# A graph network's third layer: the end of the attention cut into groups of four tiles, and interleaved with the first round of weighted sums

### What does this kernel compute?

```python
# N = 6250 nodes, E = 100000 edges sorted by dst, 128 features, 4 heads of 32
# layer 2
h = (x @ W).reshape(n, 4, 32)
e = leaky_relu((h*att_src).sum(-1)[src] + (h*att_dst).sum(-1)[dst], 0.2)
p = exp(e - segment_max(e, dst)[dst]);  z = segment_sum(p, dst)
out = segment_sum(h[src] * (p / (z[dst] + 1e-16))[:, :, None], dst).reshape(n, 128)
out = out + gat_bias + x @ skip_W + skip_b
y = layernorm(out) * ln_g + ln_b
x = layernorm(x + y)
# layer 3, three times (W1, W2, W3; relu after the first two)
xw = h @ W
h = segment_sum(xw[row] * (dinv[row] * ew * dinv[col])[:, None], col) + b
x = layernorm(x + h)
```

### Which lines change?

- `SkipAhead` (new) runs inside the attention pass, one quad per batch of edges: TensorE transposes the quad of x, ScalarE copies it, TensorE multiplies it with skip_W and adds both biases by one-row products, ScalarE keeps the result in memory on chip; then VectorE adds ln_b to x.
- The end gathers and their weighting leave the attention block for the next one. `SkipTail` is rewritten: per quad it compares the maxima (`compare`, for two quads at a time), makes weights with the division folded in (`weigh`), joins ends, own sums and the kept skip product (`join`), takes both norms by `bn_stats`/`bn_aggr` (`lay_on`), scales by ScalarE (`norm`), multiplies with W1 on TensorE (`turn`, `multiply`) and writes the rows by ScalarE (`take`). TensorE does this between the steps of round 0 (`first_round`).
- The factor products go from round 0 to round 1, whose small products begin 20 steps later (`LAG`).

```diff
+END_QUADS = 5
+JOINED = [range(0, 1)] + [range(g, min(g + 2, QUADS)) for g in range(1, QUADS, 2)]
+LAG = 20
...
     def pe(self, pe):
         for r in range(len(ROUNDS)):
...
-            for s in range(TILES):
+            if r == 0 and self.tail:
+                self.tail.first_round(pe, self)
+            for s in range(TILES if r or not self.tail else 0):
                 self.step(pe, r, s)
-                if s % 5 == 4 and s // 5 < parts:
-                    other.net(pe, before, s // 5)
-                if self.first and r == 0 and s % 3 == 2 and s // 3 < QUADS:
-                    self.spread_factors(pe, s // 3)
+                at, beyond = divmod(s - self.lag(r), 5)
+                if beyond == 4 and 0 <= at < parts:
+                    other.net(pe, before, at)
+                if self.first and r == 1 and s < QUADS:
+                    self.spread_factors(pe, s)
...
+class SkipAhead:
...
+    def pe(self, pe):
...
+        for g in range(QUADS):
+            if g:
+                pe.wait_ge(m.s_skip_copied.sem, m.s_skip_copied.at(g))
+            for n, t in enumerate(tiles_of(g)):
+                up = nc.tensor.transpose(m.psum[:, 4, n * P:(n + 1) * P], m.x[:, t, :], m.identity[:, :])
+            m.s_skip_turned.up(up)
...
+            for n, t in enumerate(tiles_of(g)):
+                nc.tensor.matmul(out[:, n, :], self.turned[:, n * P:(n + 1) * P], self.skip[:, 0, :], start=True, stop=False)
+                for bias in self.biases:
+                    mm = nc.tensor.matmul(out[:, n, :], m.ones[0:1, :], bias[0:1, :], start=False, stop=bias is self.biases[-1])
+            m.s_skip_product.up(mm)
...
 class SkipTail:
...
+    def join(self, dve, c, k, g):
...
+        c.start(nc.vector.tensor_tensor(ends, ends, over_heads(m.node_a[:, t, 0:H]), ALU.mult))
+        c.link(nc.vector.tensor_tensor(own, own, over_heads(m.node_b[:, t, 0:H]), ALU.mult))
+        m.s_end_used.up(nc.vector.tensor_tensor(own, own, ends, ALU.add))
+        dve.wait_ge(m.s_end_used.sem, m.s_end_used.at(g + 1))
+        by_head = value.rearrange("p t (h c) -> p t h c", h=H)
+        c.link(nc.vector.tensor_tensor(by_head, by_head, own, ALU.add))
+        stats, pairs, _, _ = self.scratch(g, 0)
+        self.statistics(dve, c, value, stats, pairs)
...
+    def lay_on(self, dve, c, g):
...
+        for at in range(t.stop - t.start):
+            c.start(nc.vector.scalar_tensor_tensor(value[:, at, :], value[:, at, :], pairs[:, at, 0:1], self.gain, ALU.subtract, ALU.mult))
+        self.invert(dve, c, g, 0)
+        for at in range(t.stop - t.start):
+            c.start(nc.vector.scalar_tensor_tensor(x[:, at, :], value[:, at, :], root[:, at:at + 1], x[:, at, :], ALU.mult, ALU.add))
+        c.wait()
...
+        stats, pairs, _, _ = self.scratch(g, 1)
+        self.statistics(dve, c, x, stats, pairs)
...
+    def act(self, act):
+        self.weights(act, 0)
+        for g in range(QUADS):
+            self.deviation(act, g, 0)
+            if g >= 2:
+                self.norm(act, g - 1)
+            self.deviation(act, g, 1)
+            if g >= 2:
+                self.take(act, g - 1)
+            if g in (0, QUADS - 1):
+                self.norm(act, g)
+                self.take(act, g)
+            if self.asked_after(g) is not None:
+                self.weights(act, self.asked_after(g))
...
+    def first_round(self, pe, sums):
+        self.turn(pe, 0)
+        self.multiply(pe, 0)
         for g in range(QUADS):
...
+            for n, s in enumerate(tiles_of(g)):
+                if n == 2:
+                    self.turn(pe, g + 1)
+                sums.step(pe, 0, s)
+                if n == 2:
+                    self.multiply(pe, g + 1)
```

More of the change, by code:

```diff
@@ L305, in __init__ @@
         self.s_shifted = signal("s_shifted")
+        self.s_offset = signal("s_offset")
+        self.s_skip_turned = signal("s_skip_turned")
+        self.s_skip_copied = signal("s_skip_copied")
+        self.s_skip_product = signal("s_skip_product")
+        self.s_skip_kept = signal("s_skip_kept")
+        self.s_lifted = signal("s_lifted")
+        self.s_end_used = signal("s_end_used")
+        self.s_joined = signal("s_joined")
+        self.s_stats = signal("s_stats")
+        self.s_var = signal("s_var")
+        self.s_root = signal("s_root")
+        self.s_row_turned = signal("s_row_turned")
+        self.s_row_copied = signal("s_row_copied")
+        self.s_row_product = signal("s_row_product")
+        self.s_row = signal("s_row")
     def next_pass(self):
@@ L327, in own, with skipped, ends_of @@
         return self.acc_flat[:, 0:TILES * width].rearrange("p (t w) -> p t w", w=width)
+    def skipped(self, width):
+        at = TILES * width
+        return self.big[:, at:at + TILES * D].rearrange("p (t d) -> p t d", d=D)
+    def ends_of(self, quads, width):
+        size = QUAD * width
+        begin = (SLOTS + 1) * SLOT
+        assert begin + END_QUADS * size <= GB
+        at = begin + ((quads[0] - 1) % (END_QUADS - 1) if quads[0] else END_QUADS - 1) * size
+        tiles = sum(len(tiles_of(g)) for g in quads)
+        return self.gb[:, at:at + tiles * width].rearrange("p (t w) -> p t w", w=width)
 def over_tiles(ap, width, tiles=TILES):
@@ L372, in end_gathers @@
         pool.wait_ge(stored.sem, stored.at(16 * len(range(batches)[b::BUFS])))
-    m.s_fix_row.up(nc.gpsimd.indirect_dma_start(
+    m.s_fix_row.up(m.nc.gpsimd.indirect_dma_start(
         m.fix[:, 0:width], None, runs, bass.IndirectOffsetOnAxis(ap=m.first_end[:, :], axis=0)), 16)
+def end_gathers(m, pool, runs, width):
+    nc = m.nc
     pool.wait_ge(m.s_fix_stored.sem, m.s_fix_stored.at(16))
@@ L656, with __init__ @@
 class PlaneSums:
-    def __init__(self, m, n, source, blocks, layers, weight, width, target, bias=None, relu=False, factors=None, first=False, after=None, result=None, rows=None, begun=None):
+    def __init__(self, m, n, source, blocks, layers, weight, width, target, bias=None, relu=False, factors=None, first=False, after=None, result=None, tail=None):
         self.m, self.n, self.source, self.blocks = m, n, source, blocks
@@ L668, in __init__ @@
         self.after, self.result = after, result
-        self.begin = {signal: after.begin.get(signal, signal.base) + n for signal, n in after.counts().items()} if after else dict(begun or {})
-        self.rows = rows
+        self.begin = {signal: after.begin.get(signal, signal.base) + n for signal, n in after.counts().items()} if after else {}
+        self.tail = tail
         self.parts = len(layers) + 1
@@ L700, in bank, with lag @@
         return 3 * (r % 2) + i
+    def lag(self, r):
+        return LAG if self.first and r == 1 else 0
     def product_of(self, g, n):
@@ L742, in step @@
             pe.wait_ge(m.s_drained.sem, self.at(m.s_drained, 0))
[L743 to L746, removed]
+        if r == 0 and self.tail:
+            pe.wait_ge(m.s_row.sem, m.s_row.at(s + 1))
         if r == 0 and self.after:
@@ L850, in spread_factors @@
         nodes = len(tiles_of(g)) * P
-        m.s_factors.up(m.nc.tensor.matmul(m.psum[:, 4 + g % 2, 0:nodes], m.ones[:, :], m.hidden[:, g % 2, 0:nodes], start=True, stop=True))
+        m.s_factors.up(m.nc.tensor.matmul(m.psum[:, 6 + g % 2, 0:nodes], m.ones[:, :], m.hidden[:, g % 2, 0:nodes], start=True, stop=True))
     def pe(self, pe):
@@ L875, in act @@
         m, nc = self.m, self.m.nc
[L876 to L880, removed]
         act.wait_ge(m.s_used.sem, self.at(m.s_used, TILES))
@@ L885, in act @@
         m.s_fix_ready.up(nc.scalar.copy(m.fix[:, 0:self.blocks * P], m.psum[:, 6, 0:self.blocks * P]))
+        if self.first:
+            for g in range(QUADS):
+                t = tiles_of(g)
+                act.wait_ge(m.s_factors.sem, self.at(m.s_factors, g + 1))
+                m.s_factors_copied.up(nc.scalar.copy(self.factors[:, t[0] * P:(t[-1] + 1) * P], m.psum[:, 6 + g % 2, 0:len(t) * P]))
         for r in range(len(ROUNDS)):
@@ L1199, in net_before @@
     before, old = (sums, r - 1) if r else (sums.after, len(ROUNDS) - 1)
-    if s % 5 != 4 or before is None or s // 5 >= len(quads_of(old)) * before.parts:
+    at, beyond = divmod(s - sums.lag(r), 5)
+    if beyond != 4 or before is None or not 0 <= at < len(quads_of(old)) * before.parts:
         return None
-    return before, dict(layers)[before], old, s // 5
+    return before, dict(layers)[before], old, at
 def count_layers(*layers):
@@ L1318, in take @@
                     sums.normalize(dve, g, tiles)
-            tail.dve(dve)
-            for n in range(AHEAD):
-                first.add_own(dve, n)
+            tail.dve(dve, first)
             for g in range(2):
@@ L1327, in _ @@
                     ahead, _, r1, s1 = steps[p + AHEAD]
-                    if ahead.is_own(r1 * TILES + s1):
+                    if ahead.is_own(r1 * TILES + s1) and not (ahead is first and r1 == 0):
                         ahead.add_own(dve, r1 * TILES + s1)
```

(85 more changed lines are left out.)

168 lines of the change are left out of this document (164 added, 4 removed).

### Where does the old version spend its time?

One profiled execution on the slowest core, in us unless ns is written; L12 is line 12 of the kernel. 1 busy time (PEld: TensorE's weight loads), 2 busy tenths in 40 slices (PEclk: granted clock), 3 DMA queues, 4 the chain that ended last, 5 costly groups with the idle time before them and its releaser, 6 DMA issues. The chain is left out here.

```text
span 7088.1 us, 38690 instructions
## 1 busy us (share of the span) xinstructions
PE 3209.9 (45%) x11661; PEld 2004.2 (28%) x11661; DVE 3016.5 (43%) x5694; ACT 1786.0 (25%) x1871; POOL 3469.4 (49%) x3338
## 2 busy tenths in 40 slices
PE   3000000000000079999999500000015999999999
PEld 2000000000000067777778400000013444544544
DVE  5565565555546723345667344444445000000111
ACT  1233333100000056666667322222210000000000
POOL 3677777677667755556767277777730000000000
PEclk8555555555555589999999755555557999999999
DMA  3365555208960056433358333333323888888887
GB/s 108 132 208 175 191 170 191 96 0 304 373 248 0 0 185 208 147 106 111 112 170 255 113 99 110 107 98 107 98 69 116 286 294 294 287 294 294 293 299 261
DMA packets 502441, 1242.14 MB, mean 175 GB/s; under 512 B 114227, under 2 KB 162841, under 8 KB 493273
## 3 DMA queue, kind: packets, MB, share of 16 engines
q1 hardware_dynamic: 382408, 1114.01, 46.0%
q0 software_dynamic: 119824, 125.65, 7.6%
HBM read 861.79 MB, written 377.50 MB: 175 GB/s over the span
## 5 line engine op out<-in xcount | busy, mean ns | idle before, releaser
L361 POOL DMA_INDIRECT gb<-rows,src x1564 | 1590.9, 1017 | 675.7 <-issue 545.9
L756 PE MATMUL psum<-gb,big 128*128 128x512 f32 (+1 forms) x3822 | 1579.3, 568 | 3.0 <-DVE gb L780 2.0
L595 POOL DMA_INDIRECT plane<-total,cell x782 | 846.6, 1083 | 543.9 <-DVE gb L576 187.5
L1110 ACT CAST strips<-gb 128x1024 fp32r<-128x1024 f16 (+1 forms) x764 | 805.9, 1077 | 1056.2 <-DMA gb<-plane 907.9
L1828 PE MATMUL psum<-identity,end_top 128*8 128x128 f32 (+1 forms) x2 | 0.7, 374 | 2278.1 <-issue 1173.8
L595 POOL DMA_INDIRECT plane<-begun,cell x782 | 819.3, 1048 | 323.8 <-issue 235.5
L1093 PE MATMUL psum<-strips,high 128*128 128x512 f32 (+1 forms) x1274 | 398.1, 400 | 1246.1 <-issue 1234.7
L756 PEld LDWEIGHTS psum<-gb,big 128*128 128x128 f32 x3822 | 691.5, 190 | 770.9 <-issue 770.9
L558 DVE SCALAR_TENSOR_TENSOR psum<-gb,psum 128x782 f32<-128x782 f32 (+31 forms) x782 | 490.3, 684 | 401.4 <-remote 235.6
L1828 PEld LDWEIGHTS psum<-identity,end_top 128*8 128x8 f32 (+1 forms) x2 | 0.2, 82 | 2278.8 <-issue 1174.2
L1812 ACT COPY gb<-turned 128x1632 f32<-128x1632 f32 (+3 forms) x138 | 450.6, 3266 | 727.8 <-DVE turned L1901 507.3
(11 more groups left out here) (305 smaller groups left out, 3776.8 us busy)
## 6 DMA issues: line engine op xcount, KB each, us to landing
gb<-plane SPq DMA_DIRECT2D x588, 512.0 KB, 4.4
gb<-plane SPq DMA_DIRECT2D x294, 576.0 KB, 4.8
plane<-turned SPq DMA_DIRECT2D x49, 3200.0 KB
gb<-plane SPq DMA_DIRECT2D x588, 256.0 KB
gb<-plane SPq DMA_DIRECT2D x294, 288.0 KB
plane<-turned SPq DMA_DIRECT2D x49, 1600.0 KB
runs<-gb SPq DMA_DIRECT2D x33, 1748.0 KB
runs<-gb SPq DMA_DIRECT2D x33, 1610.0 KB
```

The source lines that it names most:

```text
L361: m.s_rows[b % BUFS].up(nc.gpsimd.indirect_dma_start(m.batch(b, columns, row)[:, j, 0:width], None, table, bass.IndirectOffsetOnAxis(ap=m. ...
L595: done.up(m.nc.gpsimd.indirect_dma_start(plane, bass.IndirectOffsetOnAxis(ap=m.cell[:, r:r + 1], axis=0), total[:, r:r + 1], None), 16)
L756: mm = nc.tensor.matmul(m.psum[:, self.bank(r, 0, i), 0:nodes], rows, slot[:, a:a + nodes], start=(s == 0), stop=False)
L1110: m.s_strip_act.up(nc.scalar.copy(out, landed))
```

### How long did it take before?

| what | value |
|---|---|
| device time, median of 3 | 6791.23 us (6787.08 to 6792.89) |
| the profiled execution's span | 7088.1 us |
| PE busy | 3209.9 us, 45% |
| DVE (VectorE) busy | 3016.5 us, 43% |
| ACT (ScalarE) busy | 1786.0 us, 25% |
| POOL (GpSimd) busy | 3469.4 us, 49% |

### What did the forecast say?

VectorE was to pace round 0 at 11.4 us a group, 140 us, plus 12 and 20 us: 172 instead of 327 us, 155 us earlier. Less 12.3 and some 15 us given back, net near 127 us: 6664 us, range 6635 to 6700.

### What happened to the run time?

Run time went down by 2.3%.

| what | before | after |
|---|---|---|
| device time, median of 4 | 6792.06 us (6787.08 to 6793.98) | 6635.22 us (6629.53 to 6637.22) |
| the profiled execution's span | 7088.1 us | 6632.3 us |
| PE busy | 3209.9 us, 45% | 3276.9 us, 49% |
| DVE busy | 3016.5 us, 43% | 2949.8 us, 44% |
| ACT busy | 1786.0 us, 25% | 1846.1 us, 28% |

The ratio is 0.9769, with a 95% interval of 0.9757 to 0.9781: 156.8 us less. The profiled execution of before was long somewhere ahead of the change. A second profile of the same kernel, taken later, has a span of 6791.6 us, and the stretch of the change is as long in it as in the first, within 2 us. So stretches are compared here, not spans.

A forecast was written before the change was run, and what follows sets the result against it.

The forecast's parts named there:

- The main cause, overlap: From first end gather to round 0's fix: gathers, vector arithmetic, row products and steps overlap in 13 groups; 155 us earlier.
- Factor products that left round 0: Factor products moved from round 0 to round 1: 12.3 us given back, not counted in round 0.
- the skip product costs nothing inside the attention pass: Attention pass: GpSimd sets the pace, so the skip products put there should cost nothing.
- the size of VectorE's work per group: Round 0: 10.4 us of vector operations and about 1 us of waits, so VectorE paces at 11.4 us a group.
- TensorE's own 9.5 us: Round 0, per group: four steps at 1.94 us, 7.8 us, and eight 128-wide products at 0.22 us, about 9.5 us.
- 12 and 20 us: Around VectorE's 140 us: about 12 us ahead for first gathers and strips, about 20 us behind for last rows and steps.
- 15 us kept back for a low clock and slow gathers: Given back: some 15 us for a low TensorE clock and GpSimd's slower gathers beside a busy VectorE.
- The way to a slower kernel that the forecast named: Round 0: groups wait in turn for engines without overlap, 24 us each, 341 us instead of 327, about 6818 us; slower 0.03.

### Why was the prediction right in direction and 29 us too high?

The forecast was 6664 us in a range of 6635 to 6700; 6635.2 us was measured, for a kernel that had taken 6792.1 us. That is 0.2 us inside the range, less than the spread of the changed kernel's own runs (6629.5 to 6637.2 us): that the range held is luck.

The main cause, overlap, was right. From the first end gather to the end of round 0 it took 326.7 us and takes 156.9 us, because gathers, vector tail, row products and sum steps now run beside each other by groups of four tiles. With the rows made first and the steps run behind them the kernel took 6708.7 us, so that this overlap alone is 73.5 us of the 156.8 us. Factor products that left round 0 are 10.5 us (the forecast took their busy time, 12.3 us), and came back in round 1 as 10.6 us. Of the other 86 us some 6 are the four steps of group 0 that run ahead, some 18 are row products made beside vector work, and some 60 are cheaper vector arithmetic together with vector work during the gathers. VectorE is busy 47 us less (111.8 us instead of 158.8 us); beyond that bound the shares of the 60 us were not measured apart.

That the skip product costs nothing inside the attention pass was right. With TensorE's and ScalarE's part of it left out the kernel took 6637.8 us, no less.

The step that failed is the size of VectorE's work per group, and with it the engine that paces. The forecast counted 10.4 us of operations and 1 us of waits, 11.4 us a group, against 9.5 us for TensorE. VectorE in the changed kernel, most of a group in its timeline (start us, us, engine, line, operation, tiles, shapes, count):

```profile
4968.92 1.13 DVE L2322 SCALAR_TENSOR_TENSOR big<-big,turned,r_L_gnn_ln_g 128x128 f32<-128x128 f32 x4
4969.97 0.17 DVE L2286 RECIPROCAL turned<-turned 128x4 f32<-128x4 f32 x1
4970.17 1.14 DVE L2325 SCALAR_TENSOR_TENSOR x<-big,turned,x 128x128 f32<-128x128 f32 x4
4971.35 0.87 DVE L2264 BATCH_NORM_STATS2 turned<-x 128x6 f32<-128x128 f32 x4
4972.25 0.38 DVE L2267 BATCH_NORM_AGGREGATE turned<-turned 128x2 f32<-128x6 f32 x4
```

Independent operations issued back to back overlap: four statistics take 0.87 us though one lasts 0.281 us, and four aggregations 0.38 us though one lasts 0.158 us. The eight statistics and eight scalings of a group cost 4.0 us instead of the 4.6 us counted, and the eight aggregations 0.8 us instead of eight times 0.2 us. VectorE is busy 18.14 of 20 us between 4985 and 5005 us, 8.4 us a group. TensorE paces instead: the transposes of every second group start at 4962.50, 4981.12, 4999.75 and 5018.35 us, 9.3 us a group, so TensorE's own 9.5 us was nearly right.

Runs confirm it. With two vector products a group left out (17 us in all) a group still took 9.3 us, and the kernel 6632.1 us. With 10.6 us of matmuls left out it took 8.8 us, and the kernel 6628.0 us: VectorE then hardly waits, so 8.8 us, not 11.4 us, is what a group costs where VectorE paces. With 10.6 us of vector work added a group took 9.6 us.

Over 12.25 groups the error of 2.1 us (11.4 instead of 9.3) is 26 us, nearly all of the 29 us. The terms around it nearly cancel. Ahead of the first step, and until the last, 12 and 20 us were counted and 15 us kept back for a low clock and slow gathers, 47 us in all. Measured were 26.3 us up to the first step and, what is left of the 156.9 us after 114 us for 12.25 groups at 9.3 us, another 16.5 us, 43 us in all. The 16.5 us are mainly TensorE's 13.6 us of idle time ahead of group 1 and its first step after each pause, which took about 1.6 us more, at the lower clock. A third of that idle time comes from the order of ScalarE's work: it makes the exponentials for groups 1 and 2 only behind group 0's row product, while VectorE waits 7.2 us; with the exponentials put first TensorE idled 9.0 us. Making group 1's rows earlier as well did not remove the rest: the wait went to group 2. The gathers were no slower than before (1022 ns on average against 1052 ns). That the forecast's spare 15 us was of the right size for other reasons is chance.

For the table loads between exponential and root, 13 of 1.28 us on ScalarE, nothing was counted. In steady state they cost TensorE next to nothing, though they stand in ScalarE's chain that ends ahead of every second group: from the row product at 4974.18 us by scaling, load, exponentials, load, root and scaling to the transposes at 4981.12 us, for which TensorE was idle 0.23 us. The Trainium skill, ScalarE: Activation LUTs, section "What ACT_TABLE_LOAD costs", gives about 1283 ns a load; the trace agrees, with 1283 ns. The section adds about 1380 ns for a drain at each switch; here the exponentials start at 4924.45 us, 1.31 us after the scaling ahead of the load ended (4923.14 us), so this trace shows no such drain.

The way to a slower kernel that the forecast named, 24 us a group with no overlap, did not occur. In the code ScalarE makes the rows of a group behind the norms of the next; whether that order alone prevents it no run tested.

### What carries over to other kernels?

Where stages of different engines stand one behind the other, add up each engine's work per piece: the longest sum is the pace, and the filling of the pipeline comes on top. Count vector operations at what a row of independent ones takes, not at the duration of one, or a second engine that is close can be mistaken for the one that paces. Once two engines are within 10% of each other, lightening the one that paces soon hands the pace to the other: 10.6 us off TensorE took 8.1 us off the stretch, and 17 us off VectorE, which did not pace, 4.6 us, at the start of the pipeline.

### What did the runs show of the hardware?

- Four independent 128-wide statistics on VectorE took 0.87 us where one lasts 0.281 us, four aggregations 0.38 us where one lasts 0.158 us. The sum of the durations is not what four of them cost one behind the other.
- TensorE's granted clock was 0.50, which is 1.2 GHz, up to 4920 us, 1.00, which is 2.4 GHz, between 4926.0 and 4928.2 us at the end of its first burst of work, 0.50 again between 4941 and 4945 us, behind 13.6 us idle, and 1.00 from 4965 us. After the idle time the first step took 3.58 us for four records instead of 1.88 us. 22.8 us of idle products that ended 1.9 us before the transposes of group 0 left the transposes at 0.66 us (1.12 us without them), but the row products 0.7 us behind took 2.07 us instead of the 1.06 us of the full clock, and that group's first step 3.75 us. 6.4 us of them that ended 2.9 us before the transposes of group 1 did help that group's first step: 1.88 us.
- The first end gathers now run beside the loads of the first strips (the DMA engines are busy 56% between 4892 and 4920 us): the fourth took 5.8 us to land, in the chain of waits, against a median of 2.6 us in the kernel before. No run took the strips away.
- Most end gathers kept GpSimd busy for 0.94 us, in either kernel. Those issued beside VectorE's wide additions and products took longer: up to 1.28 us beside 512-wide ones after, up to 2.49 us beside 1584-wide ones before. The averages are 1022 ns after and 1052 ns before. They were never what TensorE waited for once the steps ran.
